# Full attention: the first local turn cut into two turns by query chunk, with due dates of their own

## The edit

The turn of segment 1, head group 0 (turn 4) becomes two turns. The first has the query chunk of 2 tiles (24 pieces, 11 units), the second the chunk of 3 tiles (40 pieces, 14 units). Each has its own maxima, flip, split, store and comparison, due seven units ahead of its own start: ahead of units 25 and 36, where all 64 pieces were due ahead of unit 25. There are 13 turns now; units and pieces are the same ones in the same order of turns, and `spread_pieces` runs on the new due dates. For a halved turn the maxima are ordered by tile and then head, so that its own rows lie together, and the store is one DMA for each tile and part (6 and 9 instead of 3). The halved turns' splits run on GpSimd, as those of turns 1 to 7 did.

```diff
-Turn = namedtuple("Turn", "segment group")
-TURNS = [Turn(s, g) for s in (EXTRA, 1, 0) for g in range(G)]
+Turn = namedtuple("Turn", "segment group tile0 tiles")
+
+TURNS = [Turn(s, g, *of) for s in (EXTRA, 1, 0) for g in range(G)
+         for of in (Q_CHUNKS if (s, g) == (1, 0) else [(0, SEG_TILES)])]
...
 def units_of(n):
-    s, _ = TURNS[n]
+    s, _, first, of_turn = TURNS[n]
     out = []
     for c, (tile0, tiles) in enumerate(Q_CHUNKS):
+        if not first <= tile0 < first + of_turn:
+            continue
...
 def pieces_of(n):
-    s, _ = TURNS[n]
+    s, _, tile0, tiles = TURNS[n]
     out = []
-    for i in range(SEG_TILES):
+    for i in range(tile0, tile0 + tiles):
...
+        def halved(n):
+
+            return TURNS[n].tiles < SEG_TILES
+
+        def max_stored(n):
+
+            return sum(48 * TURNS[m].tiles if halved(m) else 48 for m in range(0, n))
+
+        def rows_of(n):
+
+            return TURNS[n].tiles * HG
...
         def splits_on_pool(n):
 
-            return 1 <= n < 2 * G
+            return n > 0 and TURNS[n].segment != 0
...
+                    if not halved(n):
+                        pool.dma_start(seg.rearrange("r h (t q) -> r (h t) q", q=QW), max_parts[:, part]).then_inc(max_loaded, 16)
+                    else:
+                        for j in range(tiles):
+                            pool.dma_start(seg[:, :, (tile0 + j) * QW:(tile0 + j + 1) * QW],
+                                           max_parts[j * HG:(j + 1) * HG, part]).then_inc(max_loaded, 16)
...
                     if at in STARTS:
-                        pe.wait_ge(max_loaded, 48 * (UNITS[at].turn + 1))
+                        pe.wait_ge(max_loaded, max_stored(UNITS[at].turn + 1))
...
+                row = p.tile * HG + p.head if halved(p.turn) else p.head * SEG_TILES + p.tile
+                dve.reduce_max(maxes[:, p.turn, row, p.part:p.part + 1], bank[0:QW, 0:p.width],
                                AX.X).then_inc(ring_read, 1)
```

More of the change, by code:

```diff
@@ L695, in weight @@
             tile0, tiles = Q_CHUNKS[unit.chunk]
-            of_tiles = weights[:, LOCAL_TURNS.index(unit.turn), which].rearrange("p (h j a) -> p j h a", h=HG, a=1)
+            of_tiles = weights[:, LOCAL_TURNS.index(unit.turn), which].rearrange(
+                "p (j h a) -> p j h a" if halved(unit.turn) else "p (h j a) -> p j h a", h=HG, a=1)
             return of_tiles[:, tile0:tile0 + tiles].to_broadcast([QW, tiles, HG, D + 1])
@@ L701, in divided @@
             unit = UNITS[CHUNK_ENDS[i]]
-            s, g = TURNS[unit.turn]
+            s, g, *_ = TURNS[unit.turn]
             tile0, tiles = Q_CHUNKS[unit.chunk]
@@ L708, in project_and_attend_full @@
         finish_at = {STARTS[n] - MAX_STEPS: n for n in range(1, len(TURNS))}
+        def halved(n):
[4 more added lines that the diff above has]
+            return TURNS[n].tiles * HG
         def splits_on_pool(n):
-            return 1 <= n < 2 * G
+            return n > 0 and TURNS[n].segment != 0
         def split_maxima(eng, n, place):
             eng.wait_ge(ring_read, place + 1)
-            wait_past(eng, max_loaded, 48 * n)
+            wait_past(eng, max_loaded, max_stored(n))
             done = SPLIT_STEPS * n
-            eng.tensor_copy(max_parts[:, 0], flipped[:, n % 2]).then_inc(split_step, 1)
+            rows = slice(0, rows_of(n))
+            eng.tensor_copy(max_parts[rows, 0], flipped[rows, n % 2]).then_inc(split_step, 1)
             eng.wait_ge(split_step, done + 1)
-            eng.tensor_tensor(max_rest[:, 0], flipped[:, n % 2], max_parts[:, 0], ALU.subtract).then_inc(split_step, 1)
+            eng.tensor_tensor(max_rest[rows, 0], flipped[rows, n % 2], max_parts[rows, 0], ALU.subtract).then_inc(split_step, 1)
             eng.wait_ge(split_step, done + 2)
-            eng.tensor_copy(max_parts[:, 1], max_rest[:, 0]).then_inc(split_step, 1)
+            eng.tensor_copy(max_parts[rows, 1], max_rest[rows, 0]).then_inc(split_step, 1)
             eng.wait_ge(split_step, done + 3)
-            eng.tensor_tensor(max_rest[:, 1], max_rest[:, 0], max_parts[:, 1], ALU.subtract).then_inc(split_step, 1)
+            eng.tensor_tensor(max_rest[rows, 1], max_rest[rows, 0], max_parts[rows, 1], ALU.subtract).then_inc(split_step, 1)
             eng.wait_ge(split_step, done + 4)
-            eng.tensor_copy(max_parts[:, 2], max_rest[:, 1]).then_inc(split_step, 1)
+            eng.tensor_copy(max_parts[rows, 2], max_rest[rows, 1]).then_inc(split_step, 1)
         block = ctx.enter_context(nc.Block())
@@ L777, in _ @@
                 load_queries(q_local[:, 0], 0, HEADS[i], q_loaded[0][i])
-            sp.wait_ge(p_used, STARTS[G])
+            sp.wait_ge(p_used, STARTS[LOCAL_TURNS[0]])
             loads = load_later(sp, later_loaded)
@@ L813, in store_max @@
             def store_max(n):
-                s, g = TURNS[n]
+                s, g, tile0, tiles = TURNS[n]
                 pool.wait_ge(split_step, SPLIT_STEPS * (n + 1))
@@ L818, in store_max @@
                     at = slice(row, row + 1)
-                    seg = q_extra[at, 0] if s == EXTRA else q_local[at, s]
-                    pool.dma_start(seg[:, g * HG:(g + 1) * HG].rearrange("r h (t q) -> r (h t) q", q=QW),
-                                   max_parts[:, part]).then_inc(max_loaded, 16)
+                    seg = (q_extra[at, 0] if s == EXTRA else q_local[at, s])[:, g * HG:(g + 1) * HG]
+                    if not halved(n):
[4 more added lines that the diff above has]
+                                           max_parts[j * HG:(j + 1) * HG, part]).then_inc(max_loaded, 16)
             store_max(0)
@@ L850, in piece_into @@
             def piece_into(bank, p):
-                s, g = TURNS[p.turn]
+                s, g, *_ = TURNS[p.turn]
                 h, rows = g * HG + p.head, FULL_ROWS - 3
@@ L861, in flip_maxima @@
                 pe.wait_ge(negmax_done, n + 1)
-                pe.transpose(bank[0:ROWS, 0:QW], negmax[:, n], ident[0:QW, 0:QW]).then_inc(ring_ready, 1)
+                of_turn = TURNS[n]
+                own = negmax[:, n]
+                if halved(n):
+                    own = own[:, of_turn.tile0 * HG:(of_turn.tile0 + of_turn.tiles) * HG]
+                pe.transpose(bank[0:rows_of(n), 0:QW], own, ident[0:QW, 0:QW]).then_inc(ring_ready, 1)
             def turn_sums(bank, i):
@@ L877, in use_ring @@
                 if use.kind == "piece":
-                    s, g = TURNS[use.what.turn]
+                    s, g, *_ = TURNS[use.what.turn]
                     if (s, g == 0) not in waited:
@@ L889, in scores @@
                 unit = UNITS[u]
-                (s, g), (key, rows) = TURNS[unit.turn], KEY_TILES[unit.tile]
+                (s, g, *_), (key, rows) = TURNS[unit.turn], KEY_TILES[unit.tile]
                 wait_past(pe, p_ready, 2 * (u - 1) + pair + 1)
@@ L976, in piece @@
                 dve.wait_ge(ring_ready, place + 1)
-                dve.reduce_max(maxes[:, p.turn, p.head * SEG_TILES + p.tile, p.part:p.part + 1], bank[0:QW, 0:p.width],
+                row = p.tile * HG + p.head if halved(p.turn) else p.head * SEG_TILES + p.tile
+                dve.reduce_max(maxes[:, p.turn, row, p.part:p.part + 1], bank[0:QW, 0:p.width],
                                AX.X).then_inc(ring_read, 1)
@@ L985, in compare_maxima @@
             def compare_maxima(n):
-                s, g = TURNS[n]
+                s, g, *_ = TURNS[n]
                 m = LOCAL_TURNS.index(n)
                 dve.wait_ge(negmax_done, n + 1)
-                dve.tensor_scalar(extra_max[:], negmax[:, g], unmerged[:, s:s + 1], None, ALU.add).then_inc(merge_step, 1)
+                of_extra, joined = negmax[:, g], extra_max[:]
+                if halved(n):
+                    of_extra = of_extra.rearrange("p (h t) -> p t h", h=HG)
+                    joined = joined.rearrange("p (t h) -> p t h", h=HG)
+                dve.tensor_scalar(joined, of_extra, unmerged[:, s:s + 1], None, ALU.add).then_inc(merge_step, 1)
                 dve.wait_ge(merge_step, 2 * m + 1)
@@ L1029, in take_maxima @@
                 wait_past(dve, split_step, SPLIT_STEPS * (n - 1))
-                dve.tensor_copy(flipped[:, n % 2], bank[0:ROWS, 0:QW]).then_inc(ring_read, 1)
+                rows = rows_of(n)
+                dve.tensor_copy(flipped[0:rows, n % 2], bank[0:rows, 0:QW]).then_inc(ring_read, 1)
                 if not splits_on_pool(n):
```

## What the kernel has to compute

```python
# x: (4, 2048, 256); 16 heads of depth 16
x = x + attn_a(layernorm(x))     # full causal attention with a bias by distance (slopes per head)
x = x + ffn(layernorm(x))
x = x + attn_b(layernorm(x))     # attention within a band of +-64 rows
x = x + ffn(layernorm(x))

# attn_a
scores = einsum('bhqd,bhkd->bhqk', q, k) / sqrt(16) - dist * slopes     # -inf above the diagonal
out = einsum('bhqk,bhkd->bhqd', softmax(scores), v) @ Wo.T
```

## Where the time went without the edit

| | |
|---|---|
| time, median of 3 | 669.73 us (669.13 to 674.66) |
| profiled execution: own time, span of its slowest core | 666.18 us, 664.4 us |
| spans of the 8 cores | 656.1 to 664.4 us |
| granted TensorE clock, mean over the span | 0.923 to 0.934 |
| TensorE matmul busy | 562.4 us (85%) |
| VectorE busy | 435.0 us (65%) |
| ScalarE busy | 300.4 us (45%) |
| GpSimd busy | 178.6 us (27%) |

### Profiler output for the unedited kernel

One profiled execution on the slowest core, in us unless ns is written; L12 is line 12 of the kernel. 1 busy time (PEld: TensorE's weight loads), 2 busy tenths in 40 slices (PEclk: granted clock), 3 DMA queues, 4 the chain that ended last, 5 costly groups with the idle time before them and its releaser, 6 DMA issues. The chain is left out here.

```text
span 664.4 us, 11942 instructions; the slowest of 8 cores (656.1 to 664.4 us)
## 1 busy us (share of the span) xinstructions
PE 562.4 (85%) x4506; PEld 347.5 (52%) x4506; DVE 435.0 (65%) x1302; ACT 300.4 (45%) x542; POOL 178.6 (27%) x265
## 2 busy tenths in 40 slices
PE   1699838899999999999999997789891489999694
PEld 1367514454555555555555554557551256676563
DVE  3567758899878779787566751363652869872740
ACT  1234303455666666666676665124250043445331
POOL 2457511011101221412211676223572000000251
PEclk9899957899999999999999999689996579999798
DMA  4459977994045000000000000000149561000001
GB/s 101 121 138 176 97 80 157 183 185 115 2 110 142 2 1 1 2 2 2 2 1 3 2 4 1 1 0 1 39 108 156 135 184 38 3 2 4 1 17 56
DMA packets 41101, 39.47 MB, mean 59 GB/s; under 512 B 12768, under 2 KB 36644, under 8 KB 41044
## 3 DMA queue, kind: packets, MB, share of 16 engines
q1 hardware_dynamic: 38269, 36.89, 28.2%
q10 hardware_dynamic: 1623, 1.64, 0.9%
q0 software_dynamic: 1152, 0.17, 0.2%
HBM read 26.25 MB, written 9.00 MB: 53 GB/s over the span
## 5 line engine op out<-in xcount | busy, mean ns | idle before, releaser
L977 DVE TENSOR_REDUCE full_maxes<-full_pM 116x1 f32<-116x444 f32 (+12 forms) x421 | 221.7, 567 | 66.0 <-PE full_pM L856 32.1
L967 ACT ACTIVATE full_probs<-full_pS 116x696 f32<-116x696 f32 (+4 forms) x320 | 186.2, 629 | 131.8 <-PE full_pS L895 110.5
L853 PE MATMUL full_pM<-full_k_local,full_q_local 117*116 117x401 bf16 (+10 forms) x352 | 118.4, 348 | 1.8 <-DVE full_maxes L977 1.4
L911 PE MATMUL full_pO<-full_probs,v_far 116*32 116x348 f32 (+4 forms) x1280 | 108.4, 410 | 0.2
L895 PE MATMUL full_pS<-full_q_local,full_k_local 120*116 120x348 bf16 (+4 forms) x512 | 104.6, 282 | 2.8 <-ACT full_probs L967 2.2
L853 PEld LDWEIGHTS full_pM<-full_k_local,full_q_local 117*116 117x116 bf16 x352 | 44.1, 129 | 64.5 <-DVE full_maxes L977 55.6
L895 PEld LDWEIGHTS full_pS<-full_q_local,full_k_local 120*116 120x116 bf16 (+1 forms) x512 | 59.3, 132 | 21.5 <-ACT full_probs L967 10.9
L1357 DVE CUSTOM_DVE_ANT_0 band_masked<-band_pM,mask_q 128x256 bf16<-128x256 f32 (+1 forms) x138 | 48.8, 404 | 13.8 <-issue 12.9
L1346 ACT ACTIVATE band_probs<-band_pS 128x1024 f32<-128x1024 f32 (+2 forms) x40 | 37.6, 942 | 42.8 <-PE band_pS L1283 42.3
L1242 PE MATMUL band_pM<-band_k_op,band_q_op 96*128 96x256 bf16 (+1 forms) x138 | 28.2, 300 | 18.4 <-DMA band_k_op<-k_parts 17.7
L911 PEld LDWEIGHTS full_pO<-full_probs,v_far 116*32 116x32 f32 (+1 forms) x1280 | 25.4, 108 | 31.1 <-issue 24.0
(11 more groups left out here) (208 smaller groups left out, 888.2 us busy)
## 6 DMA issues: line engine op xcount, KB each, us to landing
band_q_op<-q_parts SPq DMA_DIRECT2D x18, 145.0 KB, 3.2
band_k_op<-k_parts SPq DMA_DIRECT2D x18, 145.0 KB, 3.2
full_k_local<-k_parts SPq DMA_DIRECT2D x12, 200.5 KB
full_k_local<-k_parts SPq DMA_DIRECT2D x6, 401.0 KB
full_q_local<-q_parts SPq DMA_DIRECT2D x24, 72.5 KB
full_q_local<-q_parts SPq DMA_DIRECT2D x12, 145.0 KB
q_parts<-proj_b_parts SPq DMA_DIRECT2D x4, 348.0 KB, 6.0
k_parts<-proj_b_parts SPq DMA_DIRECT2D x4, 348.0 KB, 7.9
```

Source lines behind the costliest of these rows:

```text
L853: mm = pe.matmul(bank[0:QW, 0:p.width], queries(s, h, p.tile * QW, QW, rows), keys(h, p.key, p.width, rows), start=True, stop=not p.diagonal)
L911: mm = pe.matmul(pO[VW * h:VW * (h + 1), unit.lo:unit.width], v_sb[0:rows, unit.tile, g * HG + h], probs[0:rows, u % 2, h, unit.lo:unit.wi ...
L967: act.activation(probs[0:rows, u % 2, 2 * pair:2 * pair + 2, unit.lo:unit.width], pS[0:rows, pair, :, unit.lo:unit.width], ACT.Exp).then_i ...
L977: dve.reduce_max(maxes[:, p.turn, p.head * SEG_TILES + p.tile, p.part:p.part + 1], bank[0:QW, 0:p.width], AX.X).then_inc(ring_read, 1)
```

## A guess before measuring

VectorE was taken to bound the extra turns' units, and the second stretch after the change. Terms: -11.5 + 4 = -7.5 us, all on the path, 669.7 - 7.5 = about 662; predicted 662.3 us, range 656.5 to 669.

## On the chip

New time over old: 1.0136, so slower.

The kernel after takes 678.17 us (median of 10 runs, 674.29 to 683.42), the kernel before, beside it, 669.5 us (666.97 to 674.66): a ratio of 1.0136, 95% interval 1.0104 to 1.0168. It is slower by 1.4%, about 9 us, where 7.5 us less were forecast. Some executions of every kernel here, before and after alike, run in a slower state; the ratios and the times set side by side leave them out. The profiled execution took 674.29 us, its cores 663.6 to 672.5 us at mean granted clocks of 0.918 to 0.926.

What follows compares the result with a forecast made beforehand.

Steps and rivals of the forecast that it cites:

- VectorE limits the first stretch: Units of the extra turns: VectorE, reducing score pieces to row maxima, is the limit, busy 9.81 and 9.67 of 10 us.
- an extra turn's small operations: Full attention: negated maxima, comparison and a flip for the added turn take another 1 us, partly inside the first stretch.
- 11.5 us off the first stretch: Extra turns' units, put at 63 to 65 us: with pieces moved out, the stretch loses about 11.5 us.
- The size of the relief: Extra turns' units: about 21 pieces move to the second stretch, at 567 ns each 12 us of VectorE time.
- 4 us onto the second stretch: Second stretch, some 50 us: VectorE busy goes from about 41 to about 53, becomes the limit, and adds 4 us.
- Hardly a wait for the added stores: Halved turn's second half: nine stores make 6.4 us after the flip, against some 9 us until its first unit.
- The strongest way to the other side: Both new turn starts: landing time and a late flip use up slack; second stretch grows 12 us, ending at 673 us.

## Afterwards

### Why the prediction was wrong

The work of full attention is counted in units (one key tile by one query chunk) and in score pieces, which are reduced to row maxima ahead of the turn that needs them. The "first stretch" is units 3 to 26, of the extra turns; the "second" is units 27 to 51, where the halved turn has its two starts, at units 32 and 43. The prediction was that VectorE limits the first stretch, that moving 21 pieces out of it takes 11.5 us off, that the second stretch grows by 4 us, that an extra turn's small operations cost 1 us, partly inside these sums, and that the added stores cost hardly a wait: 7.5 us less. Measured was 1.4% more, about 9 us, and full attention is longer by 9.6 us (299.7 to 309.3 us, mean of the cores).

**Main cause.** Every turn starts with TensorE waiting until the maxima of its queries have been stored by DMA, and these waits grew. In the mean of the 8 cores the wait at unit 8 went from 1.4 to 4.1 us, unit 16 got one of 1.4 us where there had been none, and the halved turn's second start, which is new, waited 3.7 us; behind most of these waits the clock was low for some microseconds. Together, waits and low clocks cost 5.4 us in the second stretch and took 6.1 us of the gain in the first, 11.5 us in all, against a net gain of 1.9 us from the moved pieces: 9.6 us more. The gain was measured by itself: with all bulk loads kept away from the stores, full attention took 297.8 us with the old turns and 295.9 us with the new ones.

Step by step:

- **VectorE limits the first stretch: right where no load is near, but by little.** With no bulk loads near, taking 18 pieces away shortened it from 58.3 to 51.0 us. A piece is work for TensorE too, which was busy 57.4 of the 58.3 us. At the 0.27 us by which each piece lengthened the second stretch, where TensorE was the busy engine, 18 pieces are worth 4.8 us (an estimate); only the other 2.5 us were VectorE's.
- **11.5 us off the first stretch: the step that failed.** In its place it lost 1.2 us (60.2 to 58.9). The step took a unit's time for VectorE's, and forgot what else a turn needs: the time from flip to start was also the time in which the stores of maxima landed. The store ahead of unit 8 landed 10 to 12.8 us after its issue while local keys and queries were loaded (DMA share 1.0), against 1.6 us without. Units with fewer pieces reach the turn's start sooner and wait there. A wait of 0.8 to 1.8 us at unit 8 stood already in the trace of before: there VectorE was not the only limit, and the prediction did not look at it. When the loads were moved away from this store and onto the next, units 3 to 10 fell to 16.8 us on all cores (20.0 to 24.8 in the kernel after) and units 11 to 18 rose to as much as 23.8 us.
- **The size of the relief: too large as well.** Even undisturbed it is 7.3 us. VectorE lost 18 operations and 8.4 us there (56.6 to 48.3 us), 0.47 us each, where 21 at the mean of 0.567 us had been put in. That mean is of durations, and those of neighbouring reductions overlap: the same row has 221.7 us busy for 421 of them, 0.527 us each. And TensorE, busy 50.8 of the 51.0 us left, gave back less than VectorE did.
- **4 us onto the second stretch: near the size, by another engine.** With no wait in it the stretch grew by 5.1 us (46.2 to 51.3). VectorE was busy 47.3 us in it, TensorE 50.7: TensorE set it, and not VectorE, as forecast. The lengths put in were off as well: 50 us for this stretch (46.2 measured), and 63 to 65 us for the first, where the 19.16 us for 8 units that it read give 57.5 us for 24 (60.2 measured).
- **Hardly a wait for the added stores: wrong.** The estimate of 6.4 us until the ninth store is issued was good (6.7 us from the split on the slowest core, 195.62 to 202.29). The slack was 7.9 us there (TensorE had nothing left to do at 203.53) and not some 9, and the landing, 4.3 to 5.3 us for each of the nine, was left out. The stores ran beside the bulk load of the later stages' weights (DMA share 1.11 from 198 to 202 us), which starts with the first local turn, and the start came 3.6 us late. With that load alone held back for 25 units the wait and the low clock vanished, and the kernel went from a ratio to before of 1.0136 to one of 1.0048. With the pieces spread as before and only the halving kept, the kernel was still at 1.0113 and the second stretch 8.1 us longer, so the halving and its nine stores are enough for most of the loss without the new spread. With that and the load held back too, waits of 1.9 to 3.2 us and 4.8 us of loss stayed: the chain of nine stores is a little too long for six short units even without traffic, where these hold the 11 pieces of the old spread. With the 17 of the new one it just fits: undisturbed, one core of eight waited, 1.45 us.
- **The strongest way to the other side** named landing time and a stretch longer by the full 12 us, and the end at 673 us. The stretch did grow by 10.6 us, but half of it was the moved pieces and half the wait at one of the two new starts, and that case still counted most of the first stretch's gain. A slower kernel had been given a chance of 0.05.

The Trainium skill, page "DMA: Bandwidth & Descriptors", section "Queues, rings and completion order", says that each DMA engine takes turns between the queues that have work for it, a packet at a time. The trace agrees in that the stores, on a queue of their own, landed while the loads went on; how the turns add up to 12.8 us no run here takes apart.

What is open: whether the kernel after, with its loads placed well, ends ahead of the kernel before. The one try misplaced two lots of loads (a wait of 16.0 us for one of them), so its 685.51 us say nothing on it; the undisturbed gain of 1.9 us is what the pair of kernels without bulk loads beside the stores gives for full attention.

### What to carry to other kernels

When work is taken out of a stretch, ask what else was timed by that work: a small store that must land before the next turn has its latency hidden behind it, and that latency is several times longer while bulk loads run. Count the slack to each such start in the new time of its units, with the landing as measured under the traffic of that place, and move bulk loads away from it. For work that moves use the busy time that goes with it and not the mean duration of one instruction, which counts overlaps twice, and look at what it costs the other engines. Add the low clock that can follow a short wait of TensorE.

### What the runs showed of the hardware

- A store of 4 to 20 short rows landed 1.5 to 1.6 us after its issue at best, and up to 12.8 us under bulk loads in the kernel after; the wait followed the loads when they were moved from one store to the next (units 3 to 10 down to 16.8 us, units 11 to 18 up to 23.8).
- With the turn halved, the pieces spread as before and the later stages' loads held back, a wait of TensorE of 1.9 us, where it had worked almost without a break, was followed by a granted clock of 0.50, which is 1.2 GHz, from 204 to 208 us; in the kernel after, behind waits of 5.8, 1.8 and 3.6 us, windows of 4 us showed 0.54, 0.59 and 0.55. Not every wait did this. At unit 16 of the kernel after, waits of 0.85 to 1.56 us on five cores were followed by a clock of 1.00, and units 11 to 18 took 17.5 to 18.2 us; behind waits of 1.67 to 1.78 us on three cores it was 0.57 to 0.59, and they took 19.8 to 20.0 us. But a wait of 3.1 us at unit 8 on one core of the kernel after, and one of 2.8 us at unit 43 in the kernel with the pieces spread as before, left it at 1.00. In the kernel after with the later stages' loads held back, the wait at unit 43 was gone and the clock stayed at 1.00 (2.4 GHz) over the same units. In the kernel after, units 38 to 51 lost 5.6 us to a wait of 3.7 us and the low clock behind it (means of the 8 cores). The Trainium skill, page "TensorE: Matmul & The Clock Gate", section "What's actually happening", says that the throttled state is the default and that activity releases it; the trace agrees, with 0.50 behind the wait of 1.9 us (204 to 208 us) and 0.96 and 1.00 in the next two windows of 4 us, in which TensorE worked without a break.
- The stretches of full attention repeat to about 0.1 us on all cores where no bulk load is near (but for one wait of 1.45 us on one core), while the stages behind it, untouched, took from 244 to 260 us. Where two kernels differ by 2 us in the middle, the time of the whole does not show it and the distance between fixed instructions does.
